# Edge blocks of a hyperbolic graph layer: bias products ahead of the block's ends, and root and logarithms behind six copies in place of ten

## What was changed

TensorE waits for the semaphore `z` ahead of the bias products in the first block alone; in later blocks only for the SiLU of the block before, which reads the same banks. The transposes still wait for `z`. ScalarE computes root and logarithms behind copies 0 to 5, and copies 6 to 11 follow.

```diff
-                copies(0, 10)
+                copies(0, 6)
                 act_norm_logs(act, e(6), e(4), e(5), e(8), e(9))
-                copies(10, 12)
+                copies(6, 12)
...
             for b in range(BLOCKS):
                 base = 12 * b
                 hold(pe, "pe", ph["a"], 2 * b)
-                pe.wait_ge(ph["z"], 2 * b + 1)
+                if b == 0:
+                    pe.wait_ge(ph["z"], 1)
                 for g in range(5):
                     mm(bank(2 + g)[0:P, :].rearrange("p (t w) -> p t w", w=D), ones[0:1, 0:P],
                        hyp_row["b1"][0:1, :].unsqueeze(1).broadcast_to([1, 8, D]), stop=False)
```

## The computation

```python
xr, xc = (x[row], x[col])
geo = sqdist(xr, xc)
d2 = jnp.concatenate([distances, geo], axis=-1)
feat = jnp.concatenate([x_tan[row], x_tan[col], d2], axis=-1)
a = jax.nn.silu(feat @ att_W1.T + att_b1)
att = jax.nn.sigmoid(a @ att_W2.T + att_b2) * edge_mask
x_local = logmap(xr, xc)
agg = jax.ops.segment_sum(x_local * att, row, num_segments=n_nodes) / NORM_FACTOR
```

## Baseline

| what | value |
|---|---|
| median time of 3 runs | 5032.32 us (5023.58 to 5041.06) |
| profiled execution, time and span | 5021.69 us, 5020.0 us |
| busy: TensorE matmuls, VectorE, ScalarE, GpSimd | 32%, 55%, 20%, 61% |
| mean granted TensorE clock | 0.681 of full |
| the five edge blocks | from about 4074 to about 4428 us of the span |
| gathers of end rows, issue to landing (4100 to 4360 us) | 2.4 us at least, median 2.6 us, 10.5 us at most |
| scatters behind them | from 4491 us on |

### Profiler output for the unedited kernel

How to read it: one execution, slowest core, us unless ns; L and a number is a source line. 1 busy time by engine, 2 the same in 40 slices (tenths; PEclk the granted TensorE clock), 3 DMA queues, 4 the chain that set the end, 5 groups by cost and what they waited for, 6 DMA issues and landing times.

```text
span 5020.0 us, 34064 instructions
## 1 busy us (share of the span) xinstructions
PE 1606.1 (32%) x8230; PEld 1348.0 (27%) x8230; DVE 2750.2 (55%) x5257; ACT 997.5 (20%) x1421; POOL 3068.7 (61%) x2679
## 2 busy tenths in 40 slices
PE   0116442151554421522422426588400026500000
PEld 0015332141443320522321415478400014300000
DVE  7772167464114677111674631177688645577568
ACT  0002211010222210211100113255303212223201
POOL 2777767778771247776777777722107787518733
PEclk9999997595776655555876958677555555555555
DMA  3131211101655521122111026565125641100044
GB/s 128 33 132 28 85 34 28 22 16 62 226 213 223 189 87 27 28 58 58 38 25 22 17 69 226 205 211 210 63 104 168 203 143 25 16 4 16 16 145 155
DMA packets 176245, 471.13 MB, mean 94 GB/s; under 512 B 57174, under 2 KB 73695, under 8 KB 176112
## 3 DMA queue, kind: packets, MB, share of 16 engines
q1 hardware_dynamic: 63912, 257.77, 14.9%
q0 software_dynamic: 83200, 81.09, 8.1%
q10 hardware_dynamic: 29000, 130.78, 6.5%
HBM read 257.09 MB, written 220.92 MB: 95 GB/s over the span
## 4 chain that ended last, share of the span: by engine, by line
POOL 44%; DVE 21%; issue 15%; PE 9%; DMA 6%; ACT 3%; DVEq 1%; SPq 0%; ACTq 0%; POOLq 0%
POOL arena L643 25%; POOL corr_dram L672 13%; PE ps L1036 7%; DVE arena L1331 6%; POOL agg_dram L688 5%; DVE pool_b L1331 3%; DVE pool_a L1331 3%; DVE scratch L1340 2%; DVE small L1340 2%; DVE scratch L1331 2%; PE ps L1159 2%; DMA pool_a<-in_x 2%; DMA pool_b<-in_x 1%; DVE arena L1677 1%; PE ps L1272 1%
## 5 line engine op out<-in xcount | busy, mean ns | idle before, releaser
L672 POOL DMA_INDIRECT corr_dram<-arena,out_i x800 | 878.4, 1098 | 259.5 <-issue 259.5
L1331 DVE TENSOR_TENSOR arena<-arena 128x40 f32<-128x40 f32 (+5 forms) x524 | 288.8, 571 | 1101.5 <-ACT arena L716 1078.4
L716 ACT ACTIVATE tr<-ps 128x256 f32<-128x256 f32 (+1 forms) x760 | 382.4, 510 | 1446.3 <-PE ps L1073 855.2
L698 POOL TENSOR_TENSOR small<-small,power 128x20 f32<-128x20 f32 x60 | 211.6, 3526 | 646.6 <-DVEq L1325 646.6
L643 POOL DMA_INDIRECT arena<-pair_dram,pair_i x400 | 458.8, 1147 | 162.4 <-issue 127.4
L643 POOL DMA_INDIRECT arena<-point_dram,src_i x200 | 237.6, 1188 | 264.6 <-DMA point_dram<-pool_b 203.9
L688 POOL DMA_INDIRECT agg_dram<-arena,out_i x200 | 242.6, 1213 | 206.8 <-DVEq L1325 143.4
L1331 DVE TENSOR_TENSOR pool_b<-pool_b 128x128 f32<-128x128 f32 (+1 forms) x1275 | 318.4, 291 | 22.1
L643 POOL DMA_INDIRECT arena<-in_x,dst_i x200 | 203.7, 1019 | 151.3 <-DVEq L1325 90.6
L1036 PE MATMUL ps<-base_w,tr 128*128 128x256 f32 x800 | 232.2, 437 | 106.8 <-ACT tr L716 106.8
L643 POOL DMA_INDIRECT arena<-point_dram,dst_i x200 | 220.2, 1101 | 60.9 <-issue 60.9
(11 more groups left out here) (296 smaller groups left out, 4869.3 us busy)
## 6 DMA issues: line engine op xcount, KB each, us to landing
arena<-corr_dram SPq DMA_DIRECT2D x80, 640.0 KB, 5.6
corr_dram<-pool_a SPq DMA_DIRECT2D x40, 640.0 KB, 8.2
u_dram<-arena ACTq DMA_DIRECT2D x40, 640.0 KB, 6.6
r_dram<-arena ACTq DMA_DIRECT2D x40, 640.0 KB, 8.7
pair_dram<-arena SPq DMA_DIRECT2D x20, 820.0 KB, 3.5
corr_dram<-arena,out_i POOLq DMA_INDIRECT x800, 2.1
xc_dram<-arena ACTq DMA_DIRECT2D x20, 640.0 KB, 9.7
gat_table<-arena ACTq DMA_DIRECT2D x20, 640.0 KB, 5.9
```

The lines of the kernel that those rows point to most:

```text
L672: gp.indirect_dma_start(corr_dram[d], bass.IndirectOffsetOnAxis(ap=out_i[d][0:P, t:t + 1], axis=0), G[d][:, t, 0:D], None, bounds_check=li ...
L698: GP.tensor_tensor(small[0:P, 4 + s, :], small[0:P, 2 + s, :], power[0:P, 1:2].broadcast_to([P, CN]), ALU.pow).then_inc(ph["rstd"], 1)
L716: return A.activation(dst, src, ACT.Copy)
L1331: link(V.tensor_tensor(o, x, y, op), w)
```

## Measured

New time over old: 0.9944, so faster.

The kernel with the change takes 5004.51 us (median of 6 runs, 4999.47 to 5009.12); the kernel before took 5032.24 us in the 6 runs beside it (5023.58 to 5041.06). The ratio is 0.9944, with a 95% interval of 0.9932 to 0.9957: faster by 28 us. The two traces differ by less, 15.3 us (spans of 5020.0 and 5004.7 us); where the rest may lie is taken up in the last experiment.

The account below looks back on a forecast made before the run. The edge blocks' chain through TensorE, ScalarE and VectorE was taken as the bound, with gathers limiting the fifth block's start: 6 us from the first four blocks plus 5 from the fifth, 5032.3 less 11 is 5021 us, within 5009 and 5033.

Parts of the forecast that it names:

- the gain of a block: Edge blocks: rank transposes start some 4 to 7.5 us earlier, depending on the copies' pace; taken as 5 us a block.
- the room in front of the fifth block: Last gather lands, so fifth block can start, about 4350.2; it started at 4356.39; first four blocks together give about 6 us.
- the earlier bias gives what the first copy had waited: Start of a block: 8.87 us of bias products leave the transposes' front, but only the first copy's 2.45 us wait is gained.
- the gathers cut off what the first four blocks gain: Ahead of the fifth block: 5 us a block can't add up over five; the last gather limits the first four to 6 us.
- the gap which the root leaves in TensorE's stream: Copies and rank products: the gap keeps TensorE's clock at the lower level; each block gains nothing or loses 2 us.
- The rival's end: Whole kernel, if the root's gap keeps TensorE's clock low: about 5035 us; slower was given 0.03.

Follow-up runs that it names:

- the last experiment: The kernel before, unchanged, traced twice more as single executions on another chip; measured 5029.31 and 5027.73 us, spans of 5027.6 and 5026.0 us.

## Looking back

### Why the prediction was right in its mechanism and wrong in two sizes

The forecast was faster by 11 us, 5021 us, with a range down to 5009 us; measured were 5004.51 us against 5032.24 us, a ratio of 0.9944 (0.9932 to 0.9957): 28 us, more than twice the forecast gain and below its range. Two steps failed: the gain of a block was put at 5 us and is 9.9 us, and the room in front of the fifth block was taken from one trace. The main cause of the gain is the place of root and logarithms: with that part alone the kernel took 5007.08 us, with the earlier bias products alone 5018.44 us, against 5030.57 us of the kernel before in the same comparison. The main cause that it isn't larger is the stream of end-row gathers on GpSimd, for which the fifth block now waits 24.82 us in the trace.

1. *That the earlier bias gives what the first copy had waited, 2.45 us and not the 8.87 us that the bias products take: right.* With the bias products alone moved, the first copy of the second block began 10.6 us into the block (4153.76 less 4143.14), before 13.1 us (4150.58 less 4137.45). The other 6.4 us had been hidden behind ScalarE's squares. What a whole block gained by it varied from -1.9 to 6.5 us in that trace, as TensorE's clock rose at another copy in each.

2. *That a block gains about 5 us: mis-sized, it gained 9.9 us in the fifth block (72.5 to 62.6 us) and 42.9 us in all five.* The prediction let the rank transposes (those of the rank-one terms, which need root and logarithms) begin 4 to 7.5 us earlier and took 5 us, a little under the middle. They begin 7.8 us earlier: 30.5 us into the fifth block (4381.98 less 4351.44) instead of 38.3 us (4394.71 less 4356.39), since three of the last four copies came at the fast pace, with 0.58 to 0.68 us of idle time before each. And a term was missing: from the rank transposes to SiLU the time fell from 8.1 us (4394.71 to 4402.82) to 5.95 us (4381.98 to 4387.93). Before, TensorE had finished its products at a granted clock of 0.98, waited 6.1 us for the rank terms (0.59 on average, 0.50 at its end) and met them at the lower of its two clock levels (0.50, 1.2 GHz): five transposes took 1.33 us. Now the products of the last copies fill that time (0.92), and the transposes take 0.71 us at the upper level (1.00, 2.4 GHz). With ten copies ahead of the root and only the bias moved they took 1.33 us, with six copies and the bias left where it was 0.71 us, so it is the order that does it. The Trainium skill, "TensorE: Matmul & The Clock Gate", under "HAM oscillation — how this bites in real kernels", describes a wait between bursts of products that sends the clock back to its low level each time; these rows agree, with a wait for VectorE in the place of one for a DMA.

3. *That the gathers cut off what the first four blocks gain: right.* The wait of 24.82 us ends with the last gather. Without 24 of the 400 gathers the changed kernel took 4980.71 us, 23.8 us less; the kernel before, without the same gathers, 5025.06 us, no measurable difference (ratio 0.9996, 0.998 to 1.0011). The blocks' own gain is thus about 44 us, of which 26 to 28 us come out with all gathers in place.

4. *That the first four blocks can give 6 us: mis-sized, because it was read from one trace.* That trace had the fifth block begin 7 us behind the landing of the last gather (the prediction counted 6, since it took the landing from the end of the gather and not from its start). Two more traces of the same kernel had 14 and 20 us. The gathers run at their own pace from the moment the points are stored, while the blocks begin behind a stage that waits for loads from DRAM for 68.7, 75.0 or 81.6 us; so the two streams shift against each other from run to run. Counted from the first gather, the fifth block of the kernel before began after 588, 595 and 601 us; with the change it began after 587 us and with the order alone after 585 us, both held by the last gather. So the first four blocks gave 1, 8 or 13 us there and not a fixed 6: the room of 7, 14 or 20 us, less the 6 us by which the gathers, which the prediction let end as before, took longer in that trace (585.5 and not 579 us from the first to the end of the last). Against the two later traces the changed kernel's trace is 22.9 and 21.3 us faster, against the first 15.3 us; without what lies ahead of the first gather it is 18.5, 23.5 and 11.3 us. The timed 26 to 28 us lie above all of these, and the rest was in no trace and stays open. That the kernel before pays for each late start in full, and the changed kernel, with its wait in between, needn't, is argued and not shown: it was traced once.

5. *That the gap which the root leaves in TensorE's stream might keep its clock low through copies and rank products: only for single copies.* With the order alone changed, copy 5 of the third block came 1.33 us behind copy 4, the fast pace, and behind the root copy 9 came 2.45 us behind copy 8, the slow one. But in every traced block with six copies the rank transposes took 0.71 or 0.72 us, so the level was up again where it counts. The rival's end, about 5035 us, so didn't come.

### What to carry to other kernels

When one engine waits for a step on another's queue, put that step at the point of the queue where the request arrives, if what then comes behind it can be done while the requester works. Look also at TensorE: an idle time that closes there can change the clock of what follows. When a stage gets shorter, look for the stream that had been just ahead of it: the room between the two shifts from run to run, and needs more than one trace. Two parts that meet the same limit needn't add up (12 and 23.5 us by the medians made 26 us here, though the intervals don't exclude a sum), so each has to be timed alone.

### What the runs showed of the hardware that was not expected

The granted clock didn't rise during the bias products, 8.87 us of TensorE work without a gap on a single row of weights (0.50 in the fourth block before); the transposes behind them still ran at the lower level (eight in 1.97 us). The level rose in the midst of the copies, at another copy from block to block: in the kernel before the pace of the copies changed after the fourth copy of the first block and only after the tenth of the second, so that from the first copy to the tenth 13.8 and 20.7 us passed. That is 6.9 of the 11.8 us between these two blocks (63.7 and 75.5 us); their scans, 9.27 and 13.47 us, are another 4.2 us, for which no cause was looked for.

The gathers don't keep one pace. From the first gather to the end of the last, the stream took 579 to 580 us in the three traces of the kernel before and 585.5 us after the change (3764.3 to 4349.8), with the same 400 instructions; with the order alone it was 583.5 us, with the earlier bias alone 585.5 us. The cause is open. That the earlier work of VectorE in the blocks slows them explains it only in part, if at all: of the 6 us of the changed kernel about 3.5 had come by the 200th gather, ahead of the first block. What all traces do show is one slow gather around each block's scans: while most gathers take 1.00 us, one of 2.77 us begins 1.9 us ahead of the scans of each block that still has gathers beside it, and in the first block the next one takes 8.99 us, about as long as the scans (9.27 us). What makes them slow was not tried.
